# The weighted sum of a graph attention layer: fp32 operands before, pairs of fp16 parts after

### What is the reference?

```python
def _L1_gnn_ref(x, edge, W, a):
    h = x @ W
    src, dst = (edge[0], edge[1])
    s = h @ a[:f_out]
    t = h @ a[f_out:]
    logit = s[src] + t[dst]
    e = jnp.exp(-jax.nn.leaky_relu(logit, ALPHA))
    rowsum = jax.ops.segment_sum(e, src, num_segments=n)
    msg = e[:, None] * h[dst]
    h_prime = jax.ops.segment_sum(msg, src, num_segments=n)
    h_prime = h_prime / rowsum[:, None]
    return jax.nn.relu(h_prime)
...
x = _layernorm(x + _L1_gnn_ref(x, edge_index, L1_gnn_W, L1_gnn_a), axis=-1)
```

### Which lines change?

- The weights and the sender rows are kept as two fp16 parts instead of two fp32r parts. So that the parts fit fp16's range, weights are scaled by 16 and rows by 32 (as biases of the exponentials), SPAN falls from 40 to 4, and one more matmul and a wider maximum check the column norms of the weight matrix.
- Sender tiles are taken in units: tile 0 alone, then pairs. Weighing stays per tile; rounding and remainder run on a whole unit (128 x 1792). There are 5 buffers of two tiles instead of 4 of one.
- For all groups but the last, finishing of rows moves from VectorE: ScalarE divides, sums, squares and normalises, GpSimd adds the input and takes the root, VectorE keeps the reciprocals and one operation on the variances.
- The spreads of s over the partitions, which the first group needs ahead of the second, are made every fourth tile, not every second.

```diff
-SPAN = 40.0
+SPAN = 4.0
+W_NORM = 2.0
+WEIGHT_SCALE = 16.0
+ROW_SCALE = 32.0
...
+            pe.wait_ge(weights.squared, 3)
+            nc.tensor.matmul(tp[0:1, 0, P:P + D], c["ones"][:], weights.squares[:], start=True, stop=True)
...
-            nc.vector.tensor_reduce(wide[:, 0:1], tp[0:1, 0, 0:P], AX.X, ALU.max).then_inc(st_ends, 1)
+            nc.vector.tensor_reduce(wide[:, 0:1], tp[0:1, 0, 0:P + D], AX.X, ALU.max).then_inc(st_ends, 1)
...
-    slots = 4
+    slots = 5
+    units = [(0,)] + [(t, t + 1) for t in range(1, TILES, 2)]
+    UNITS = len(units)
...
-        high, low = sb("d_rows_high", [P, TILES, HT], F32R), sb("d_rows_low", [P, TILES, HT], F32R)
+        high = sb("d_rows_high", [P, TILES, HT], F16)
+        wgt = sb("d_weights", [P, slots, 2, cols])
+        low = sb("d_rows_low", [P, TILES, HT], F16)
...
-        wgt, wh, wl = sb("d_weights", [P, slots, cols]), sb("d_weights_high", [P, slots, cols], F32R), \
-            sb("d_weights_low", [P, slots, cols], F32R)
-        rd, rs = sb("d_rweights", [P, GROUP]), sb("d_rstd", [P, GROUP])
-        stats, mv, ve = sb("d_stats", [P, nc.vector.BN_STATS_DIM]), sb("d_mv", [P, GROUP, 2]), sb("d_var_eps", [P, GROUP])
+        wh, wl = (sb(f"d_weights_{s}", [P, slots, 2, cols], F16) for s in ("high", "low"))
...
-        KEEP = 1
-        FINISH = 4
-        APART = 4
-        THREES = 20
+        KEEP, INVERT, SCALE, SUM, SQUARE, VARIANCE, NORMAL, AT_ONCE = 2, 5, 6, 8, 10, 13, 15, 4
+        SPREAD_EVERY, SPREAD_LATER = 4, 4
...
+            def variances(J):
+                dve.wait_ge(squared, J * GROUP + GROUP)
+                nc.vector.tensor_scalar(ve[:], squares[:], 1.0 / D, EPS, ALU.mult, ALU.add).then_inc(var_ready, GROUP)
...
-                def weights_low(J, t):
-                    dve.wait_ge(rounded, J * TILES + t + 1)
-                    free_block(dve, used, J, t)
-                    nc.vector.tensor_tensor(wl[:, slot(t), :], wgt[:, slot(t), :], wh[:, slot(t), :],
-                                            ALU.subtract).then_inc(split, 1)
+                def weights_low(J, u):
+                    dve.wait_ge(rounded, J * UNITS + u + 1)
+                    free_unit(dve, used, J, u, per_tile=True)
+                    nc.vector.tensor_tensor(unit_of(wl, u), unit_of(wgt, u), unit_of(wh, u), ALU.subtract).then_inc(split, 1)
                 def body(J, finish):
                     dve.wait_ge(s_ready, spreads if finish else FIRST)
-                    for t in range(TILES):
-                        if finish and t == FINISH:
+                    for u, tiles in enumerate(units):
+                        if finish and u == INVERT:
                             invert(J - 1)
-                        weigh(J, t)
-                        if not finish and t == 0:
-                            for m in range(ROWS_AHEAD - 1):
-                                rows_low(m)
-                            weights_low(J, 0)
-                        if t >= (1 if finish else 2):
-                            weights_low(J, t - 1)
-                        if not finish:
-                            if t + ROWS_AHEAD < TILES and (t + ROWS_AHEAD) % GROUP == 0:
-                                set_ones((t + ROWS_AHEAD) // GROUP)
-                            if t + ROWS_AHEAD - 1 < TILES:
-                                rows_low(t + ROWS_AHEAD - 1)
-                        r, late = divmod(t - FINISH - 2, APART)
-                        if finish and late == 0 and 0 <= r < GROUP:
-                            add_and_stats(J - 1, r)
-                        if finish and late == 2 and 0 <= r < GROUP:
-                            normalise(J - 1, r)
-                    weights_low(J, TILES - 1)
+                        for t in tiles:
+                            weigh(J, t)
+                            if not finish and t == 0:
+                                for m in range(ROWS_AHEAD - 1):
+                                    rows_low(m)
+                            if not finish:
+                                if t + ROWS_AHEAD < TILES and (t + ROWS_AHEAD) % GROUP == 0:
+                                    set_ones((t + ROWS_AHEAD) // GROUP)
+                                if t + ROWS_AHEAD - 1 < TILES:
+                                    rows_low(t + ROWS_AHEAD - 1)
+                            if not finish and t == 0:
+                                weights_low(J, 0)
+                        if u >= (1 if finish else 2):
+                            weights_low(J, u - 1)
+                        if finish and u == VARIANCE:
+                            variances(J - 1)
+                    weights_low(J, UNITS - 1)
...
-                def round_high(J, t):
-                    act.wait_ge(weighted, J * TILES + t + 1)
-                    free_block(act, used, J, t)
-                    nc.scalar.copy(wh[:, slot(t), :], wgt[:, slot(t), :]).then_inc(rounded, 1)
+                def round_high(J, u):
+                    act.wait_ge(weighted, J * TILES + units[u][-1] + 1)
+                    free_unit(act, used, J, u, per_tile=True)
+                    nc.scalar.copy(unit_of(wh, u), unit_of(wgt, u)).then_inc(rounded, 1)
+                def rows_of(J, u, at):
+                    return range(AT_ONCE * (u - at), min(GROUP, AT_ONCE * (u - at + 1))) if u >= at else range(0)
+                def scale(J, r):
+                    if r == 0:
+                        act.wait_ge(inverted, 2 * J + 2)
+                    act.wait_ge(kept, J * GROUP + r + 1)
+                    nc.scalar.activation(y[:, r, 0:D], y[:, r, 0:D], ACT.Copy, scale=rd[:, r:r + 1]).then_inc(divided, 1)
+                def add_up(J, r):
+                    act.wait_ge(added, J * GROUP + r + 1)
+                    if r >= 1:
+                        act.wait_ge(row_summed, J * (GROUP + 1) + r)
+                    nc.scalar.activation(junk[:], y[:, r, 0:D], ACT.Copy, accum_out=row_sums[:, r:r + 1]).then_inc(row_summed, 1)
+                def negate_means(J):
+                    act.wait_ge(row_summed, J * (GROUP + 1) + GROUP)
+                    nc.scalar.activation(shift[:], row_sums[:], ACT.Copy, scale=-1.0 / D).then_inc(row_summed, 1)
+                    act.wait_ge(row_summed, J * (GROUP + 1) + GROUP + 1)
+                def square(J, r):
+                    if r >= 1:
+                        act.wait_ge(squared, J * GROUP + r)
+                    nc.scalar.activation(junk[:], y[:, r, 0:D], ACT.Square, bias=shift[:, r:r + 1],
+                                         accum_out=squares[:, r:r + 1]).then_inc(squared, 1)
+                def normal(J, r):
+                    if r == 0:
+                        act.wait_ge(shifted, J + 1)
+                    nc.scalar.activation(y[:, r, 0:D], y[:, r, 0:D], ACT.Identity, bias=shift[:, r:r + 1],
+                                         scale=rs[:, r:r + 1]).then_inc(ready, 1)
                 def body(J, finish):
-                    for t in range(TILES):
-                        round_high(J, t)
-                        if finish and t == KEEP:
+                    for u, tiles in enumerate(units):
+                        round_high(J, u)
+                        if finish and u == KEEP:
                             keep(J - 1)
-                        if not finish:
+                        if finish:
+                            for r in rows_of(J, u, SCALE):
+                                scale(J - 1, r)
+                            for r in rows_of(J, u, SUM):
+                                add_up(J - 1, r)
+                            if u == SQUARE:
+                                negate_means(J - 1)
+                            for r in rows_of(J, u, SQUARE):
+                                square(J - 1, r)
+                            for r in rows_of(J, u, NORMAL):
+                                normal(J - 1, r)
...
+            with pool.If(flag == 0):
+                with pool.Fori(0, GROUPS - 1) as J:
+                    pool.wait_ge(xm_in, 16 * J + 16)
+                    for r in range(GROUP):
+                        pool.wait_ge(divided, J * GROUP + r + 1)
+                        nc.gpsimd.tensor_tensor(y[:, r, 0:D], y[:, r, 0:D], xm[:, r, 0:D], ALU.add).then_inc(added, 1)
+                    pool.wait_ge(var_ready, LAST_NORMS + J * GROUP + GROUP)
+                    nc.gpsimd.tensor_tensor(rs[:], ve[:], c["half"][:].broadcast_to([P, GROUP]), ALU.pow).then_inc(rstd_ready, GROUP)
+                    pool.wait_ge(rstd_ready, LAST_NORMS + J * GROUP + GROUP)
+                    nc.gpsimd.tensor_tensor(shift[:], shift[:], rs[:], ALU.mult).then_inc(shifted, 1)
...
-                    a, b = wh[:, slot(t), r * P:(r + 1) * P], wl[:, slot(t), r * P:(r + 1) * P]
+                    a, b = weights_of(wh, t)[:, r * P:(r + 1) * P], weights_of(wl, t)[:, r * P:(r + 1) * P]
...
```

(87 more changed lines are left out.)

5 lines of the change are left out of this document (4 added, 1 removed).

### Where does the old version spend its time?

The page is one execution under the profiler, slowest core; times in us unless marked ns, Lnnn a source line. Parts: engine busy times, 40 slices in busy tenths (PEclk is TensorE's granted clock), DMA queues, the critical chain, the costliest instruction groups (busy, mean ns, idle before and its releaser), DMA issues.

```text
span 2378.0 us, 47113 instructions
## 1 busy us (share of the span) xinstructions
PE 2313.5 (97%) x16121; PEld 1780.0 (75%) x16121; DVE 1946.9 (82%) x3254; ACT 1044.6 (44%) x1880; POOL 615.2 (26%) x679
## 2 busy tenths in 40 slices
PE   7999979999999999899999998999999999999997
PEld 5777645555555555466666665999999999999997
DVE  8999977777777777577777775899989898989897
ACT  2444445555555555344444544554343334333432
POOL 5999921111111111243444331000000010101010
PEclk9999989999999999999999999999999999999999
DMA  2111133333333333501241101564646555554543
GB/s 80 49 46 46 35 119 134 136 145 127 156 128 143 138 128 155 198 32 63 78 131 61 55 32 63 126 134 95 125 93 122 93 107 109 96 117 94 125 92 84
DMA packets 416739, 243.02 MB, mean 102 GB/s; under 512 B 333872, under 2 KB 408368, under 8 KB 410320
## 3 DMA queue, kind: packets, MB, share of 16 engines
q1 hardware_dynamic: 408336, 231.40, 35.3%
q10 hardware_dynamic: 7056, 6.43, 0.8%
q0 software_dynamic: 1200, 3.28, 0.5%
HBM read 48.25 MB, written 112.48 MB: 68 GB/s over the span
## 4 chain that ended last, share of the span: by engine, by line
PE 47%; issue 35%; POOL 2%; DMA 1%; DVE 1%; SPq 0%; POOLq 0%; ACT 0%; ACTq 0%
PE b_pagg L1556 22%; PE u_hf L681 11%; PE u_mo L665 7%; PE b_pcounts L1567 6%; POOL d_rstd L1939 2%; PE u_tp L654 2%; PE u_tp L725 0%; DMA u_agg<-agg 0%; DMA e_pair<-in_pairs,e_idx_now 0%; SPq L613 0%; DVE b_lo_hot L1142 0%; DMA agg<-b_sums 0%; SPq L172 0%; DVE b_key_hot L1142 0%; SPq L176 0%
## 5 line engine op out<-in xcount | busy, mean ns | idle before, releaser
L1965 PE MATMUL d_acc<-d_rows_high,d_weights_high 128*128 128x258 f32 x2401 | 678.7, 283 | 6.5 <-DVE d_weights_low L1821 4.4
L1966 PE MATMUL d_acc<-d_rows_low,d_weights_high 128*128 128x258 f32 x2401 | 677.4, 282 | 0.0
L1967 PE MATMUL d_acc<-d_rows_high,d_weights_low 128*128 128x258 f32 x2401 | 677.1, 282 | 0.0
L1556 PE MATMUL b_pagg<-x_parts,b_counts 128*128 128x512 f16 x2401 | 581.8, 379 | 0.0
L1910 ACT CAST d_weights_high<-d_weights 128x896 fp32r<-128x896 f32 x343 | 323.6, 945 | 481.1 <-DVE d_weights L1813 254.7
L1965 PEld LDWEIGHTS d_acc<-d_rows_high,d_weights_high 128*128 128x128 f32 x2401 | 454.0, 189 | 7.4 <-issue 5.6
L1966 PEld LDWEIGHTS d_acc<-d_rows_low,d_weights_high 128*128 128x128 f32 x2401 | 454.0, 189 | 0.0
L1967 PEld LDWEIGHTS d_acc<-d_rows_high,d_weights_low 128*128 128x128 f32 x2401 | 453.9, 189 | 0.0
L1595 ACT CAST b_counts<-b_pcounts 128x784 f16<-128x784 f32 x392 | 318.3, 812 | 296.4 <-PE b_pcounts L1567 293.3
L1821 DVE TENSOR_TENSOR d_weights_low<-d_weights,d_weights_high 128x896 fp32r<-128x896 f32 x343 | 373.0, 1087 | 44.1 <-ACT d_weights_high L1910 42.8
L1813 DVE SCALAR_TENSOR_TENSOR d_weights<-d_s_exp,d_t_cap,d_counts 128x896 f32<-128x896 f16 (+1 forms) x343 | 392.8, 1147 | 11.6 <-issue 9.2
(11 more groups left out here) (174 smaller groups left out, 2669.7 us busy)
## 6 DMA issues: line engine op xcount, KB each, us to landing
edge_counts<-b_counts SPq DMA_DIRECT2D x49, 1568.0 KB, 5.1
node_table<-u_table SPq DMA_DIRECT2D x7, 903.0 KB, 4.7
qx<-in_x SPq DMA_DIRECT2D x49, 128.0 KB, 2.0
x_table<-x_tile ACTq DMA_DIRECT2D x49, 128.0 KB, 1.7
agg<-b_sums SPq DMA_DIRECT2D x49, 128.0 KB, 4.2
u_x<-x_table SPq DMA_DIRECT2D x7, 896.0 KB, 5.2
u_agg<-agg SPq DMA_DIRECT2D x7, 896.0 KB, 7.3
u_nodes<-in_x SPq DMA_DIRECT2D x7, 896.0 KB, 5.1
```

Source lines behind the costliest of these rows:

```text
L1556: last = nc.tensor.matmul(pagg[:, o, :], c16[:, o, hi, :], x1_parts[:, hi].rearrange("p m d -> p (m d)"), start=(hi == 0), stop=(hi == TIL ...
L1965: nc.tensor.matmul(acc[:, r, 0:HT], a, high[:, t, :], start=(t == 0), stop=False)
L1966: nc.tensor.matmul(acc[:, r, 0:HT], a, low[:, t, :], start=False, stop=False)
L1967: return nc.tensor.matmul(acc[:, r, 0:HT], b, high[:, t, :], start=False, stop=(t == TILES - 1))
```

### What were the times without the change?

| | us |
|---|---|
| three runs, median | 2382.27 |
| profiled execution, device time | 2379.74 |
| its span in the trace | 2378.0 |
| TensorE (PE) busy | 2313.5 (97%) |
| weight loads (PEld) busy | 1780.0 (75%) |
| VectorE (DVE) busy | 1946.9 (82%) |
| ScalarE (ACT) busy | 1044.6 (44%) |
| GpSimd (POOL) busy | 615.2 (26%) |
| mean granted TensorE clock, as a share of full speed | 0.989 |

### What did the forecast say?

TensorE's matmuls were taken to set the last stage's length, with VectorE keeping up. 2382 less 48 (six later groups) and 3.5 (first group) gave about 2330 us; forecast 2328 us, range 2308 to 2352.

### What happened to the run time?

The kernel now needs 0.83% less time.

The changed kernel takes 2362.43 us against 2382.27 us: ratio 0.9917, 95% interval 0.99 to 0.9934, 19.8 us less. One of the five executions of each kernel was far slower than its others (2927.3 us before, 8377.31 us after), and the ratio is that of the others. The forecast was 2328 us.

A forecast was written before the change was run, and what follows sets the result against it.

The forecast's parts named there:

- TensorE sets the later groups: Six groups after the first: matmuls every 111 ns, not 119.0; 114.4 us a group, 8 us less, 48 us in all.
- VectorE and ScalarE keep up in the later groups: Later groups: VectorE needs 106 us a group, under TensorE's 114; half-idle ScalarE takes on some 14 us of row work.
- The feared rival: Row work on ScalarE and GpSimd delays rounding; VectorE sets 126 us a group, 2405 us in all; chance of slower 0.05.
- merging two remainders gives back 3.5 us: First group: VectorE, busy 59.5 of 60 us as it also splits rows, gains only 3.5 us from merged remainders.
- what merging saves: VectorE's remainder: two tiles together take about 2.02 us, against 1087 ns for each tile before.

### Why the direction was right and the size wrong

The forecast was 2328 us; 2362.43 were measured, against 2382.27 before. The main cause: the change shortens the six later groups and the tail by 58.2 us, and a new wait in the first group, of VectorE for a row that ScalarE rounds too late, takes 41.2 us of that back. With the one dependence behind that wait moved, and all the rest of the change kept, the kernel took 2317.66 us instead of 2362.43.

- *Step that held: TensorE sets the later groups, and its matmuls of 258 columns come closer together, 111 ns apart instead of 119.* Measured 109.8 ns (1093 in 120 us). The forecast gain of 48 us over six groups came out as 58.2 us with the tail, of which 9.2 ns x 6174 matmuls are 56.8 us. So without the wait the sum would have been some 10 us too high, most of it because the matmuls came 1.4 ns closer than the 111.2 ns of the forecast's 114.4 us a group. Weight loads shorten from 189 to 98 ns on average (LDWEIGHTS of the same products, both traces). The Trainium skill, page "TensorE: Matmul & The Clock Gate", section "Weight-path perf modes — Fast Weight Load (FWL) and DoubleRow", says that fast weight load is on for 128 weights of a type other than FP32; the halved loads agree, if fp32r counts as FP32 there. No run here separates the load from the matmul, so whether the load is what made fp32r slower stays open.
- *Step that held: VectorE and ScalarE keep up in the later groups.* From 1680 to 1800 us, in the second group, TensorE was busy all 120 us; four of the six later groups took 113.3 us, two 116.1 and 114.8, against 123 to 125 us before. The feared rival, that row work on ScalarE delays the rounding there, did not occur in a way that reached TensorE there.
- *Step that failed: in the first group VectorE's work alone counts, and merging two remainders gives back 3.5 us.* The first group ended 41.2 us later instead. The forecast added up VectorE's operations and compared them with TensorE's, but did not follow the order: after weighing the second tile of a pair, VectorE splits a row whose rounding ScalarE makes after rounding that very pair. Before, the row that it asked for stood only behind the rounding of the tile before, which had been weighed one step earlier, and such waits came to 5.5 us; now VectorE stands still for 2.16 us in nearly every pair, 48 us in sum. Splitting each row one step later removed it (waits 3.6 us, time 44.8 us less), an added copy of 0.85 us in that chain lengthened the time by 20.3 us and cost nothing once the chain was cut, and rounding rows further ahead in the same order changed only 3 us.
- *Step left out: the spreads of s every fourth tile.* The forecast gave them no price. With spreads every second tile, the whole change takes 2427.33 us, slower than the kernel before: ScalarE waits in its order for a spread that TensorE makes between its products. Without pairs (and with the split moved), the kernel with spreads every second tile took 2318.10 us, so it is the pairs that need the rarer spreads.
- *Mis-sized: what merging saves.* From lengths, two remainders of 1.087 us against one of 2.02 give 0.15 us a pair. But VectorE's operations overlap in the timeline: the next starts 1.00 us after a single remainder and 1.93 us after a double one, so a pair saves 0.07 us. Without pairs, the kernel with the row split later took 2318.10 us, with them 2317.66.
- *Parts.* fp16 parts alone, put into the kernel before, gave 2333.04 us. With the split moved, either the pairs (with finishing on VectorE, 2319.28 us) or the finishing on other engines (without pairs, 2318.10 us) is enough for the remaining 15 us; both together add nothing. Each of these also has more buffers than the kernel with fp16 alone, so that the buffers do part of it is not excluded.

### What carries over to other kernels?

When a loop is regrouped into larger units, list for every engine what it waits for, in program order, and look for a request that stands behind the answer to the request just made; adding up busy times shows none of this. Here moving such a request by one step gave back 44.8 us and cost nothing that was measured. If a stage has a first pass with extra work, price it apart from the others: here the later passes gained more than was forecast, and the first gave back seven tenths of it.

### What was not expected of the hardware?

VectorE slows down while GpSimd adds rows. GpSimd's seven additions of one group in the timeline of the changed kernel (start, length, count last):

```profile
...
1683.18 12.46 POOL L2027 TENSOR_TENSOR d_y<-d_y,d_xmid 128x256 f32<-128x256 f32 x7 [204.36 <-ACT d_y L1957]
```

VectorE beside and after them, in the same timeline:

```profile
...
1682.82 2.69 DVE L1853 SCALAR_TENSOR_TENSOR d_weights<-d_s_exp,d_t_cap,d_counts 128x896 f32<-128x896 f16 x2
1685.43 2.55 DVE L1861 TENSOR_TENSOR d_weights_low<-d_weights,d_weights_high 128x1792 f16<-128x1792 f32 x1
1687.90 3.15 DVE L1853 SCALAR_TENSOR_TENSOR d_weights<-d_s_exp,d_t_cap,d_counts 128x896 f32<-128x896 f16 x2
1690.97 2.55 DVE L1861 TENSOR_TENSOR d_weights_low<-d_weights,d_weights_high 128x1792 f16<-128x1792 f32 x1
1693.45 3.15 DVE L1853 SCALAR_TENSOR_TENSOR d_weights<-d_s_exp,d_t_cap,d_counts 128x896 f32<-128x896 f16 x2
1696.52 2.01 DVE L1861 TENSOR_TENSOR d_weights_low<-d_weights,d_weights_high 128x1792 f16<-128x1792 f32 x1
1698.45 2.20 DVE L1853 SCALAR_TENSOR_TENSOR d_weights<-d_s_exp,d_t_cap,d_counts 128x896 f32<-128x896 f16 x2
```

Two weighings take 3.15 us beside GpSimd's additions and 2.20 us after them, a remainder 2.55 against 2.01 us. In a kernel with the rows finished on VectorE, and so no additions on GpSimd, the weighing is back at 1145 ns on average, against 1192 in the changed kernel. The Trainium skill, page "SBUF — State Buffer", section "Who interferes with whom", says that a VectorE instruction with two inputs in SBUF contends with a GpSimd instruction that reads SBUF; the trace agrees. In this group that costs VectorE (2.69 + 2.55 + 3.15 + 2.55 + 3.15) - (3 x 2.20 + 2 x 2.01) = 3.5 us, which it had to spare.

In the first group of the changed kernel TensorE came out of a wait of 8.3 us for VectorE with matmuls 215 ns apart, twice the 109.8 ns of the later groups. That is the lower of its two clock levels, 1.2 GHz instead of 2.4:

```profile
...
1505.59 0.38 PE L2058 MATMUL d_acc<-d_rows_high,d_weights_high 128*128 128x258 f16 x1 [8.34 <-DVE d_weights_low L1861]
1505.76 0.42 PE L2059 MATMUL d_acc<-d_rows_low,d_weights_high 128*128 128x258 f16 x1
1505.97 0.42 PE L2060 MATMUL d_acc<-d_rows_high,d_weights_low 128*128 128x258 f16 x1
...
```

The granted clock of 1490 to 1530 us is 0.79 on average. It did not set the length of this group: VectorE's pairs keep their 7.11 us from 1503 to 1645 us, and neither VectorE nor ScalarE waits for any of these matmuls there (ScalarE waits for the spreads alone, 3.8 us in all).
